# Graph attention heads: two heads per step in halves of TensorE, scores as x M x^T, and the mask folded into a scaled adjacency

**Profiler page.** The page is one execution under the profiler, slowest core; times in us unless marked ns, Lnnn a source line. Parts: engine busy times, 40 slices in busy tenths (PEclk is TensorE's granted clock), DMA queues, the critical chain, the costliest instruction groups (busy, mean ns, idle before and its releaser), DMA issues. The chain is left out here.

```text
span 1817.4 us, 41965 instructions
## 1 busy us (share of the span) xinstructions
PE 1688.3 (93%) x10300; PEld 1431.9 (79%) x10300; DVE 1542.2 (85%) x3847; ACT 1268.7 (70%) x2305; POOL 1028.2 (57%) x1769
## 2 busy tenths in 40 slices
PE   7998699999999999999999999999998996779993
PEld 5665588888888888888888888888885775658883
DVE  3244699999999999999999999999985888946766
ACT  3222688888888887878788888888865674367762
POOL 1102577777777777777777777777754552320100
PEclk9999699999999999999999999999997998867776
DMA  7000000000000000000000000000000000000002
GB/s 136 1 1 0 4 14 10 13 9 13 9 13 9 13 9 13 9 13 10 12 12 9 12 9 12 9 13 9 13 8 1 1 1 1 1 0 1 1 1 47
DMA packets 56103, 21.39 MB, mean 12 GB/s; under 512 B 46321, under 2 KB 55537, under 8 KB 56049
## 3 DMA queue, kind: packets, MB, share of 16 engines
q1 hardware_dynamic: 54064, 20.07, 4.9%
q10 hardware_dynamic: 1984, 0.66, 0.2%
HBM read 18.62 MB, written 2.10 MB: 11 GB/s over the span
## 5 line engine op out<-in xcount | busy, mean ns | idle before, releaser
L388 POOL TENSOR_SCALAR ng<-mx 128x1 f32<-128x1 f32 x640 | 317.7, 496 | 479.0 <-DVE mx L1120 459.3
L636 ACT ACTIVATE ex<-sc,ng 128x512 f32<-128x512 f32 x576 | 419.3, 728 | 239.9 <-POOL ng L388 239.7
L1143 DVE SCALAR_TENSOR_TENSOR pr<-sc,cc,ex 128x512 f32<-128x512 f32 x576 | 525.7, 913 | 2.0 <-ACT ex L636 1.6
L1120 DVE CUSTOM_DVE_ANT_0 sc<-bank,A 128x512 f32<-128x512 f32 x576 | 393.4, 683 | 48.3 <-PE bank L814 32.9
L702 PE MATMUL bank<-ident,pr 128*128 128x128 f32 x2560 | 403.7, 282 | 0.7 <-DVE v_lo_all L1152 0.5
L702 PEld LDWEIGHTS bank<-ident,pr 128*128 128x128 f32 x2560 | 321.9, 145 | 102.3 <-issue 27.5
L871 PE MATMUL bank<-pT 128*128 128x256 f32 x1024 | 306.5, 381 | 1.1 <-DVE v_lo_all L1152 1.0
L606 ACT COPY pT<-bank 128x512 f32<-128x512 f32 x384 | 226.8, 591 | 63.6 <-PE bank L702 56.5
L873 PE MATMUL bank<-v_hi_all,x_st_all 128*128 128x256 f32 x512 | 240.4, 470 | 0.0
L808 PE MATMUL bank<-XT,hr 128*128 (+1 forms) x512 | 223.6, 437 | 11.4 <-issue 8.2
L809 PE MATMUL bank<-XT,hl 128*128 (+1 forms) x512 | 202.8, 396 | 0.0
(11 more groups left out here) (154 smaller groups left out, 3268.9 us busy)
## 6 DMA issues: line engine op xcount, KB each, us to landing
bb_pair<-in_L_gnn_bh_dram SPq DMA_DIRECT2D x64, 128.0 KB, 2.9
wo_slot<-in_L_gnn_W_out_dram SPq DMA_DIRECT2D x128, 32.0 KB, 1.9
G<-in_x_dram SPq DMA_DIRECT2D x4, 512.0 KB, 9.1
X<-in_x_dram SPq DMA_DIRECT2D x4, 512.0 KB, 6.8
out_dram<-X SPq DMA_DIRECT2D x16, 128.0 KB, 2.2
A<-in_adj_dram SPq DMA_DIRECT2D x4, 256.0 KB, 5.0
v_st_all<-in_L_gnn_Wh_dram ACTq DMA_DIRECT2D x4, 128.0 KB, 5.8
ex<-in_L_gnn_W_dram ACTq DMA_DIRECT2D x4, 32.0 KB, 7.4
```

Of the source, the lines that this page charges most:

```text
L388: pool.tensor_scalar(ng[:, slot], mx[:, slot], -1.0, None, ALU.mult).then_inc(ph.neg, 1)
L636: act.activation(ex[:, k % 4, :], sc[:, k % 4, :], ACT.Exp, bias=ng[:, k % 4:k % 4 + 1]).then_inc(ph.E, 1)
L1120: dve.tensor_tensor_reduce(sc[:, k % 4, :], src, A[:, t, :], 1.0, LOWEST, ALU.mult, ALU.max, mx[:, k % 4:k % 4 + 1]).then_inc(ph.mx, 1)
L1143: dve.scalar_tensor_tensor(out=pr[:, kp % 4, :], in0=sc[:, kp % 4, :], scalar=cc[:, kp % 4:kp % 4 + 1], in1=ex[:, kp % 4, :], op0=ALU.not_ ...
```

**Starting point.**

- time, median of 3 runs: 1821.26 us (1805.22 to 1843.48)
- profiled execution: its own time, its span: 1819.26 us, 1817.4 us
- busy in the span: PE 93%, DVE 85%, ACT 70%, POOL 57%
- 600 to 876 us, inside the heads stage: PE 273.3, DVE 272.6, ACT 224.4, POOL 210.6 of 276 us
- granted TensorE clock, 240 to 1200 us: 1.00 of full speed
- granted TensorE clock, 1560 to 1818 us: 0.73

**Computes.**

```python
def gat_layer(x, graph, W, b):
    h = x @ W                                              # heads: 64 -> 128
    s = jnp.einsum('bnd,bmd->bnm', h, h) * graph
    s = jnp.where(s == 0.0, NEG_INF, s)                    # -1e16
    a = jax.nn.softmax(s, axis=2)
    return jnp.einsum('bnm,bmd->bnd', a, h) + b
heads = jax.vmap(lambda W, b: gat_layer(flow_x, graph, W, b))(Wh, bh)   # 8 heads
cat = ...                                                  # B x N x (8 * 128)
x = leaky_relu(cat, 0.01)
out = gat_layer(x, graph, W_out, b_out)                    # 1024 -> 64, the "outer" attention
return leaky_relu(out, 0.01)
```

**Modification.** Two heads of one batch now go through the stage together, in 64 pairs of four steps, written out without a loop. The scores' left factor is x M of 64 features per head, head 0 on partitions 0 to 63 and head 1 on 64 to 127; three float32r products (high-high, low-high, high-low) of 64 rows each make one head's scores. The attention weights multiply x (64 features) and not h: the two heads' results stand in the two halves of the columns of one bank, are divided by the row sums, and only then multiplied by W, get the bias and the leaky ReLU, and are multiplied by W_out, which sums over the heads in PSUM. The adjacency is scaled by 2^-40, the exponential scales back by 2^40, and `(s == 0) - s` replaces the separate mask after the exponential, whose instruction on ScalarE now also gives the row sums. The transposing of x moves into the stage, one batch ahead. The loads of biases and of W_out move to the start. The outer and last attentions take the scaled adjacency too.

```diff
-            transposed_x(0)
-            attention(heads)
+            def heads_pe():
+                def features(j):
+                    pe.wait_ge(h_xl, j // 4 + 1)
+                    par = j // 4 % 2
+                    pe.matmul(banks[7][:, :], m_st[:, j % 4, :], xh[par], start=True, stop=False)
+                    pe.matmul(banks[7][:, :], m_st[:, j % 4, :], xl[par], start=False, stop=True).then_inc(h_a_pe, 1)
...
+                for g in range(HSTEPS + HTAIL):
+                    i, t = divmod(g, T)
+                    if g < HSTEPS:
+                        if t == 0:
+                            pe.wait_ge(h_al, i + 1)
+                        if g >= 1:
+                            pe.wait_ge(h_mx, 2 * g)
+                        par, bp = i % 2, i // 4 % 2
+                        tile = slice(t * P, (t + 1) * P)
+                        side = [slice(h * D, (h + 1) * D) for h in range(2)]
+                        for h in range(2):
+                            pe.matmul(banks[h][:, :], hr[side[h], par, tile], xh[bp][side[h], :], start=True, stop=False)
+                        for h in range(2):
+                            pe.matmul(banks[h][:, :], hl[side[h], par, tile], xh[bp][side[h], :], start=False, stop=False)
+                        for h in range(2):
+                            pe.matmul(banks[h][:, :], hr[side[h], par, tile], xl[bp][side[h], :], start=False, stop=True)\
+                              .then_inc(h_S, 1)
+                    if t == 3 and 0 <= i - 2 < PAIRS:
...
+                        for h in range(2):
+                            rows = slice(h * D, (h + 1) * D)
+                            pe.matmul(banks[6 + h][:, :], wm_raw[rows, iz % 4, h * HID:(h + 1) * HID], pxn[rows, :],
+                                      start=True, stop=True).then_inc(h_Z, 1)
+                    if 0 <= g - 2 < HSTEPS:
+                        f = g % 2
+                        for h in range(2):
+                            pe.wait_ge(h_E, 2 * (g - 2) + h + 1)
+                            if g - 2 >= 1:
+                                pe.wait_ge(h_pt, 2 * (g - 3) + h + 1)
+                            for m in range(T):
+                                mm = transpose(banks[2 + h][:, m * P:(m + 1) * P], pr[:, 2 * f + h, m * P:(m + 1) * P])
+                            mm.then_inc(h_T, 1)
...
+                    if 0 <= g - 6 < HSTEPS:
+                        ia, m = divmod(g - 6, T)
...
+                        for h in range(2):
+                            mm = pe.matmul(banks[4][h * D:(h + 1) * D, :], xd[:, ia // 4 % 2, m, 0, :],
+                                           pT_all[:, ia % 2, h, m, :], start=(m == 0), stop=(m == T - 1))
...
+                    if t == 1 and 0 <= i - 3 < PAIRS:
...
+                        for h in range(2):
+                            mm = pe.matmul(banks[5][h * D:(h + 1) * D, :], wo_all[:, ig % 4 * 2 + h, :], zz[:, h, :],
+                                           start=(ig % 4 == 0), stop=(ig % 4 == 3))
+                        mm.then_inc(h_G, 1)
...
+            def heads_act():
...
+                        for h in range(2):
+                            act.wait_ge(h_T, 2 * (g - 2) + h + 1)
+                            act.copy(pT_all[:, iq % 2, h, :, tq * P:(tq + 1) * P],
+                                     banks[2 + h][:, :].rearrange("p (m c) -> p m c", m=T)).then_inc(h_pt, 1)
...
+                            act.activation(zz[:, h, :], banks[6 + h][:, :], ACT.Identity,
+                                           bias=bh_col[:, head:head + 1]).then_inc(h_z, 1)
...
+                        act.wait_ge(h_ng, g + 1)
...
+                            act.activation(pr[:, 2 * f + h, :], ex[:, 2 * f + h, :], ACT.Exp,
+                                           bias=ng2[:, f, h:h + 1], scale=-GROW,
+                                           accum_out=h_ls[:, i % 2, h, t:t + 1]).then_inc(h_E, 1)
...
+            def leaky(n):
...
+                pool.tensor_scalar(low[:, :], zz[:, n % 2, :], 0.0, 0.99, ALU.min, ALU.mult).then_inc(h_low, 1)
+                pool.wait_ge(h_low, n + 1)
+                pool.tensor_tensor(zz[:, n % 2, :], zz[:, n % 2, :], low[:, :], ALU.subtract).then_inc(h_lr, 1)
...
+                        pool.wait_ge(h_mx, 2 * g + 2)
+                        pool.tensor_scalar(pb[:, f, :], mx2[:, f, :], 0.0, GROW, ALU.is_equal, ALU.mult).then_inc(h_pb, 1)
+                        pool.tensor_scalar(pn[:, f, :], mx2[:, f, :], -GROW, None, ALU.mult).then_inc(h_pb, 1)
...
+                        pool.tensor_tensor(ng2[:, f, :], pb[:, f, :], pn[:, f, :], ALU.add).then_inc(h_ng, 1)
+                    if t == 2 and 0 <= i - 1 < PAIRS:
+                        copy_reciprocals(i - 1)
+                    if t == 3 and 0 <= i - 2 < PAIRS:
+                        leaky(2 * (i - 2))
+                    if t == 0 and 0 <= i - 3 < PAIRS:
+                        leaky(2 * (i - 3) + 1)
...
+            def heads_dve():
...
+                            dve.tensor_tensor_reduce(sc[:, 2 * f + h, :], banks[h][:, :], A[:, t, :], 1.0, LOWEST, ALU.mult,
+                                                     ALU.max, mx2[:, f, h:h + 1]).then_inc(h_mx, 1)
...
+                        dve.tensor_tensor(pxn[:, :], banks[4][:, :], rcbc, ALU.mult).then_inc(h_pxn, 1)
...
+                            dve.scalar_tensor_tensor(out=ex[:, 2 * f + h, :], in0=sc[:, 2 * f + h, :], scalar=0.0,
+                                                     in1=sc[:, 2 * f + h, :], op0=ALU.is_equal, op1=ALU.subtract)\
+                               .then_inc(h_w, 1)
```

More of the change, by code:

```diff
@@ L24 @@
 LOWEST = -3.0e38
+PAIRS = B * HEADS // 2
+HSTEPS = PAIRS * T
+HTAIL = 15
+SHRINK = 2.0 ** -40
+GROW = 2.0 ** 40
 def value_wait(engine, semaphore, value):
@@ L62, in gnn_stack_program @@
         b2_col = sb("b2_col", [P, 1])
[L64 to L67, removed]
+        m_hi = sb("m_hi", [P, 4, 2, D], F32R)
+        m_st = sb("m_st", [P, 4, P], F32R)
+        bh_col = sb("bh_col", [P, HEADS])
+        wo_all = sb("wo_all", [P, HEADS, D])
+        fold = sb("fold", [P, D])
         bo_bc = sb("bo_bc", [P, D])
@@ L138, in gnn_stack_program @@
         y2 = share
+        x_sides = x_st_all[:, :, :, :].rearrange("p s t c -> p s (t c)")
+        xh = [x_sides[:, par, :] for par in range(2)]
+        xl = [x_sides[:, 2 + par, :] for par in range(2)]
+        h_ls = sb("h_ls", [P, 2, 2, T])
+        h_rc = sb("h_rc", [P, 2, 2, T])
+        rcbc = hb[:, :, :, :].rearrange("p u t d -> p (u t d)")
+        pxn = z
+        zz = hf
+        pb = sb("pb", [P, 2, 2])
+        pn = sb("pn", [P, 2, 2])
+        with ExitStack() as heads_only:
+            xd = heads_only.enter_context(nc.sbuf_tensor("xd", [P, 2, T, 2, D], F32))
+            rcd = heads_only.enter_context(nc.sbuf_tensor("rcd", [P, T, 2, D], F32))
+            gT2 = heads_only.enter_context(nc.sbuf_tensor("gT2", [P, N], F32))
+            low = heads_only.enter_context(nc.sbuf_tensor("low", [P, N], F32))
+        XT = sb("XT", [P, B * N], F32R)
         banks = [ctx.enter_context(nc.psum_tensor(f"bank{i}", [P, N], F32)) for i in range(8)]
@@ L183, in gnn_stack_program @@
         s_m = sem("s_m")
-        s_bb = sem("s_bb")
-        s_wo = [sem(f"s_wo{s}") for s in range(2)]
-        s_gz = sem("s_gz")
+        s_hw = sem("s_hw")
+        s_scaled = sem("s_scaled")
+        s_fold = sem("s_fold")
+        s_mhi = sem("s_mhi")
+        s_mst = sem("s_mst")
+        h_xd = sem("h_xd")
+        h_xt_pe = sem("h_xt_pe")
+        h_xh = sem("h_xh")
+        h_xl = sem("h_xl")
+        h_a_pe = sem("h_a_pe")
+        h_ah = sem("h_ah")
+        h_al = sem("h_al")
+        h_S = sem("h_S")
+        h_mx = sem("h_mx")
+        h_w = sem("h_w")
+        h_pb = sem("h_pb")
+        h_ng = sem("h_ng")
+        h_E = sem("h_E")
+        h_T = sem("h_T")
+        h_pt = sem("h_pt")
+        h_av = sem("h_av")
+        h_rcp = sem("h_rcp")
+        h_rcd = sem("h_rcd")
+        h_rcb_pe = sem("h_rcb_pe")
+        h_rcbc = sem("h_rcbc")
+        h_pxn = sem("h_pxn")
+        h_Z = sem("h_Z")
+        h_z = sem("h_z")
+        h_low = sem("h_low")
+        h_lr = sem("h_lr")
+        h_G = sem("h_G")
+        h_gev = sem("h_gev")
+        h_gn_pe = sem("h_gn_pe")
+        h_gn = sem("h_gn")
         s_w3 = sem("s_w3")
@@ L231, in __init__ @@
                     self.P = sem(f"{kind}_P")
[L232 to L246, removed]
+                self.hn_pe = sem(f"{kind}_hn_pe")
+                self.y = sem(f"{kind}_y")
                 if kind == "last":
@@ L296, in _ @@
                          iv.unsqueeze(1).to_broadcast([1, B, D])).then_inc(s_iv, 16)
+            sp.dma_start(wo_all[:, :, :], Wo.rearrange("(h d) c -> d h c", d=HID)).then_inc(s_hw, 16)
+            for h in range(HEADS):
+                sp.dma_start(bh_col[:, h:h + 1], bh[h].rearrange("(p a) -> p a", a=1)).then_inc(s_hw, 16)
```

(124 more changed lines are left out.)

350 lines of the change are left out of this document (185 added, 165 removed).

**Estimate beforehand.** TensorE bounded the heads stage before; afterwards ScalarE at 3.7 us, taken as 4.0 with waits, times 264 steps gives 1056 us against 1149, and 15 to 25 us of transposing moves into the loop: 1695 us predicted, range 1605 to 1820.

**Effect.** Slower: a run takes 2.8% more time than it did.

The changed kernel takes 1871.78 us (median of 10 runs, 1857.73 to 1894.66) against 1825.56 us for the kernel before on the same chips. The ratio is 1.0284, 95% interval 1.0237 to 1.033: slower by 2.8%, outside the range given. The profiled execution has a span of 1872.9 us against 1817.4.

The account below looks back on a forecast made before the run.

Parts of the forecast that it names:

- TensorE bounds the stage before, 4.45 us for two tiles: Heads stage before the change: TensorE hands out score tiles with hardly a gap, 4.45 us a step, times 256 steps.
- The halves overlap: TensorE in the new heads stage: row halves and column halves each overlap in pairs, 3.1 us a step against 5.1.
- The rival in which they run after each other, 2000 us: Halves do not overlap, a step costs TensorE 5.1 to 5.3 us; chance of slower by over 2%: 0.17.
- TensorE's own step, 3.1 us and some for changes of shape: TensorE's work per new step with overlap: 0.7 + 0.86 + 0.85 + 0.65 = 3.1 us, plus some for changing the array's shape.
- ScalarE at 3.7 us a step sets the pace: Heads stage, ScalarE: two copies and two summing exponentials, 3.0 us, plus some 0.7 for other copies; TensorE no longer sets the pace.
- The reading of the sum (0.19 us): ScalarE's exponentials in the heads stage now also sum: 0.73 + 0.19 us each, two a step.
- VectorE at 3.1 us: VectorE per step: two masked maxima at 0.68, two cheaper fused operations and some 0.4 of the rest, about 3.1 us.
- ScalarE will wait now and then: I take 4.0 us a step: Heads stage: GpSimd's long leaky operations sit ahead of the next step's bias, so a step is taken as 4.0 us.
- The separate transposing of x, 15 to 25 us: Transposing of x before the heads stage, some 15 to 25 us, goes into the loop.
- The forecast's own sum: Heads stage: 264 steps at 4.0 us, 1056 against 1149 us, 90 less; the separate transposing, 15 to 25 us, goes too.
- its even pipeline: Heads stage at an even 3.7 us a step, which would give 80 us more.

**Why the prediction was wrong.**

The cause of the slowdown is the leaky ReLU on GpSimd. It takes 6.8 us a pair of heads (two heads, 1.94 us for the minimum and product and 1.45 us for the subtraction), and TensorE, which used to be busy with hardly a gap, waits for it: directly, 1.85 us a pair ahead of the product with W_out, and by way of the biases, which stand behind it in GpSimd's order: ScalarE's exponentials wait 4 us a pair for them, against 2.1 us without the leaky on GpSimd. With the leaky moved to VectorE, one fused operation of 0.69 us per head, and nothing else changed, the kernel took 1708 us, 6% (4 to 8%) below the kernel before. That run keeps the changes of the array's shape and the code written out without a loop, so neither of them explains the slowdown. With the leaky's second operation made longer, 1.35 us a pair, the kernel took 1977 us, 105 us more than the change.

- **TensorE bounds the stage before, 4.45 us for two tiles: right.** TensorE was busy 273.3 of 276 us there.
- **The halves overlap: right.** Two products on two halves of the rows started together every 0.23 us, the price of one before. The Trainium skill says in "TensorEngine Tiling (Array Packing)", section "Key Properties", that different tiles work in parallel; this trace agrees. The rival in which they run after each other, 2000 us, did not occur.
- **TensorE's own step, 3.1 us and some for changes of shape: too low.** It was busy 227.9 us in 58 steps, 3.9 us. Three score pairs took 0.90 us and not 0.7, eight transposes up to 1.02 and not 0.86, the value products 1.01 and not 0.85; pairs after a change of shape started 0.34 apart in place of 0.23. Still less than the 4.45 us before, so this did not make it slower.
- **ScalarE at 3.7 us a step sets the pace: wrong.** It was busy 181.3 us in 58 steps, 3.1 us. The reading of the sum (0.19 us) was added to each exponential in the forecast, but it overlaps the next one: two exponentials with the reading between them started 0.72 us apart (at 716.84 and 717.56 us of the changed kernel's trace), the length of one exponential. VectorE at 3.1 us was right (184.3 / 58 = 3.2).
- **"ScalarE will wait now and then: I take 4.0 us a step": the step that failed.** The leaky operations were seen to stand ahead of the biases, but for the waits that they cause the forecast took 0.3 us a step on top of ScalarE's 3.7, without a sum, and for the W_out product's wait nothing. A row of the page before had a price:

```profile
L411 POOL TENSOR_TENSOR hl<-hf,hr 128x512 fp32r<-128x512 f32 x144 | 185.6, 1289 | 23.7 <-ACT hr L574 6.7
```

A two-input operation of 128 x 512 took GpSimd 1.29 us. Two operations per head, even at 1.29 each, are 5.2 us a pair, and they measured 6.8. They lie on a path that TensorE's order of work closes: the W_out product waits for the second head's leaky, and the next scores stand behind it. The step came to 4.76 us, against 4.09 with the leaky on VectorE, and the stage to 1229 us, not 1056.

- **The separate transposing of x, 15 to 25 us: about right.** The stage began 14.5 us earlier, just under that.

The kernel with the leaky on VectorE, at 4.09 us a step and 1708 us, comes near the forecast of 4.0 us and 1695 us. That is partly luck: there TensorE is busy 3.7 us a step and ScalarE 3.1, where the forecast had 3.1 and 3.7, so two errors offset each other. The forecast's own sum, 1821 less 93 and 15 to 25, gives 1703 to 1713 us; 1695 leans towards its even pipeline.

How the leaky acts took more runs than one. The place of the W_out product alone is not it: taken one step later, the wait came back ahead of the value products, by way of the bias, the exponential and the copy of the row sums, and the kernel took 1957 us. The bias on VectorE, as one operation, left 1834 us, as much as one operation for the bias on GpSimd (1835 us). Both moves together left 1853 us in the faster of its executions, because there the two-input subtraction on GpSimd met VectorE's fused operations twice a pair (2.4 us for two of them in place of 1.28). Only with a one-input operation in place of the subtraction as well, which leaves out the leaky's result, did the time fall, to 1735 us. The Trainium skill, "GPSIMD Engine Reference", section "Key points", says that GpSimd shares its SBUF interfaces with VectorE and contends with VectorE instructions that have two SBUF inputs; the fused operation is given its tile twice, and the trace agrees. In the change as it stands the contention is hidden behind the length: the longer one-input operation alone made it slower. By TensorE's own time, a pair of the change takes 2.7 us more than one with the leaky on VectorE: 1.9 us of idle time (3.3 against 1.4), about as much as the wait ahead of the W_out product, and 0.75 us of longer busy time at a granted clock of 0.97 against 0.99. How much of that idle time the late biases upstream cause stays open, since cutting either wait brought out the next.

**What to carry to other kernels.**

When a change frees the engine that was the bound, price every operation of the slow engines that stands in an in-order queue ahead of something the next step needs, not only each engine's total: GpSimd was busy 64% of the time here and still set the end. A wait that the profile shows at one instruction may have a second route behind it; move the work, or shorten it, before moving the instruction that waits. And look at whether another engine's operation (here a fused maximum on VectorE, 67% busy in this stage, 0.69 us for 3.4) does the same work off the path.

**What the hardware showed that was not expected.**

- GpSimd's operation with one input and two constants (minimum, product; 128 x 512) took 1.94 us, longer than its two-input subtraction, 1.27 us in the median.
- GpSimd's two-input operation and VectorE's fused operation delay each other: VectorE's pair went from 1.28 to 2.37 us, the subtraction from 1.27 to 1.67 us. A one-input operation that began beside a fused pair did less: the pair took 1.70 us and the operation 2.32 in place of 1.93. Where the one-input operation had begun first, the pair kept 1.28 us (at 717.38 us of the changed kernel's trace). VectorE's masked maximum, which reads one tile from PSUM, stayed between 0.64 and 0.69 us throughout.
- TensorE's clock fell with the waits. The granted clock, 1.00 in the stage before, was 0.97 in the same window of the change, 0.92 with the W_out products one step later and 0.91 with the leaky's second operation made longer; there, right after 2.85 us of idle time, four W_out instructions took 1.98 us at a granted clock of 0.50, the lower of the two levels (1.2 and 2.4 GHz), where they take 1.08 at 1.00. Part of what the longer waits cost is this, and it reached beyond the stage: with the W_out products one step later, the outer attention behind it took 31 us longer than in the change, with the same code, at a granted clock of 0.73 against 0.92.
